# Attention scores from q and k in two parts of a rounded four-byte format, two row halves of TensorE side by side, for three bf16 parts in 75 rows

### What does this kernel compute?

```python
# x: 2 x 1024 x 128, float32; 16 heads of 8, 4 groups of keys and values
q = (x @ Wq).reshape(B, T, 16, 8)
k = (x @ Wk).reshape(B, T, 4, 8)
v = (x @ Wv).reshape(B, T, 4, 8)
k = jnp.repeat(k, 4, axis=2)
v = jnp.repeat(v, 4, axis=2)
scores = jnp.einsum('bqhd,bkhd->bhqk', q, k) * SCALE
weights = jax.nn.softmax(scores, axis=-1)
out = jnp.einsum('bhqk,bkhd->bqhd', weights, v).reshape(B, T, 128) @ Wo
# around it:
x = x + _layernorm(attention(_layernorm(x)))
x = x + _layernorm(experts(_layernorm(x)))   # 32 experts, 4 of them for each token, and a shared one
```

### What does the change do?

Q and k are split into two parts in a rounded four-byte format (float32r). Four products of eight rows and two shift rows make 34 rows. Heads of the first two groups stand in rows 0 to 33, those of the other two in rows 64 to 97, and one score pair is now one matmul of 128 keys by 512 in each half of the rows. What was read back from DRAM lands in float32 and is copied once into float32r tiles: q tile by tile on VectorE, k in four chunks on ScalarE and VectorE. GpSimd and VectorE fill the rows of the shift.

```diff
-QBUFS = 3
+QBUFS = 2
 PV_BANK, ROUTE_BANK, TAIL_BANK = 6, 7, 5
 V_BANK, K_BANK = 6, 7
-NPART = 3
+NPART = 2
 PROD = NPART * HD
 SHIFT0 = NPART * PROD
 STACK = SHIFT0 + NPART
+SIDE = 64
+ROWS = SIDE + STACK
+HALF = GROUPS // 2
+AHEAD = 2
...
-        qsplit = dram("qsplit", [P, NPART, TOK], BF16)
-        ksplit = dram("ksplit", [NPART, CHUNKS, GROUPS * HD, NPART, CH], BF16)
-        shift_dram = dram("shift_dram", [NPART, HEADS * TOK], BF16)
+        qsplit = dram("qsplit", [P, NPART, TOK])
+        ksplit = dram("ksplit", [NPART, CHUNKS, GROUPS * HD, NPART, CH])
+        shift_dram = dram("shift_dram", [NPART, HEADS * TOK])
...
-        kst = sb("kst", [STACK, CHUNKS * GROUPS * CH], BF16)
+        kst = sb("kst", [ROWS, CHUNKS * HALF * CH], F32R)
+        qst = sb("qst", [ROWS, AHEAD, HEADS // 2, P], F32R)
 
         region = sb("region", [P, HEADS * TOK // 2])
-        qst = region[0:STACK, :].bitcast(BF16)
+        qlanded = region[0:ROWS, :]
...
+        klanded = rows[0:ROWS].rearrange("p t j w -> p (t j w)")[:, 0:2 * HALF * CH]
...
                 sp.wait_ge(q_stored[c], 16)
-                for a in range(NPART):
-                    sp.dma_start(qst[a * PROD:(a + 1) * PROD, :].rearrange("p (h n) -> p h n", h=HEADS)[:, :, tokens],
-                                 qsplit.rearrange("(h d) c n -> (d c) h n", d=HD)[:, :, tokens]).then_inc(landed, 16)
+                for side in range(2):
+                    for a in range(NPART):
+                        at = side * SIDE + a * PROD
+                        sp.dma_start(qlanded[at:at + PROD, :].rearrange("p (h n) -> p h n", n=TOK)[:, :, tokens],
+                                     qsplit[side * SIDE:(side + 1) * SIDE].rearrange("(h d) c n -> (d c) h n", d=HD)[:, :, tokens]).then_inc(landed, 16)
...
+                if b:
+                    sp.wait_ge(k_rounded[0], 1)
+                    sp.wait_ge(k_rounded[1], 1)
+                for c in range(2):
+                    for side in range(2):
+                        for a in range(NPART):
+                            at = side * SIDE + a * PROD
+                            sp.dma_start(klanded[at:at + PROD, c * HALF * CH:(c + 1) * HALF * CH].rearrange("p (h n) -> p h n", n=CH),
+                                         ksplit[a, 2 * b + c, side * HALF * HD:(side + 1) * HALF * HD].rearrange("(h d) a n -> (d a) h n", d=HD)).then_inc(k_stacked[b], 16)
...
+            def blank_q(t):
+
+                for side in range(2):
+                    at = side * SIDE + SHIFT0
+                    gp.memset(region[at:at + SHIFT0, :].rearrange("r (h n) -> r h n", n=TOK)[:, :, t * P:(t + 1) * P], 0.0).then_inc(q_blank, 1)
+                    pool.wait_ge(q_blank, 2 * t + side + 1)
+
+            pool.wait_ge(vals_zero, 2)
+            blank_q(0)
...
             def hi_q(c):
 
                 act.wait_ge(q_psum, c + 1)
+                if c == CHUNKS - 1:
+                    act.wait_ge(maxima, CHUNKS + 1)
                 if c >= QBUFS:
                     act.wait_ge(q_stored[c - QBUFS], 16)
-                sc.copy(qparts[:, c % QBUFS, 0, :], banks[:, 2 + c, :]).then_inc(q_hi, 1)
-
-            def mid_q(c):
-
-                act.wait_ge(q_rest, c + 1)
-                sc.copy(qparts[:, c % QBUFS, 1, :], qrest[:, c % 2, :]).then_inc(q_mid, 1)
+                sc.copy(qparts[:, c % QBUFS, 0, :].bitcast(F32R), banks[:, 2 + c, :]).then_inc(q_hi, 1)
 
             def hi_k(b):
 
                 act.wait_ge(qkv_psum, 2 * b + 2)
-                sc.copy(kparts[64 * b:64 * b + 64, 0, :], banks[64 * b:64 * b + 64, K_BANK, :]).then_inc(k_hi, 1)
-
-            def mid_k(b):
-
-                act.wait_ge(k_rest, b + 1)
-                sc.copy(kparts[64 * b:64 * b + 64, 1, :], krest[64 * b:64 * b + 64, :]).then_inc(k_mid, 1)
+                if b:
+                    act.wait_ge(maxima, CHUNKS + BATCH)
+                sc.copy(kparts[64 * b:64 * b + 64, 0, :].bitcast(F32R), banks[64 * b:64 * b + 64, K_BANK, :]).then_inc(k_hi, 1)
...
             hi_q(2)
+            sc.activation(stds[:, 0, :], mvs[:, 0, :, 1], ACT.Exp)
             hi_q(3)
             hi_k(1)
-            sc.activation(stds[:, 0, :], mvs[:, 0, :, 1], ACT.Exp)
-            mid_q(2)
-            mid_q(3)
-            mid_k(1)
+            act.wait_ge(k_blank, 2)
+            act.wait_ge(k_stacked[0], K_STACK)
+            sc.copy(kst[:, 0:HALF * CH], klanded[:, 0:HALF * CH]).then_inc(k_rounded[0], 1)
...
             def score_pair(p):
 
                 t, kt = p // SEG, p % SEG // 2
-                for j in range(2):
-                    g = 2 * (p % 2) + j
-                    keys = (t // KT) * (2 * GROUPS * CH) + (kt // CT * GROUPS + g) * CH + kt % CT * P
-                    asked = qst.rearrange("r (h n) -> r h n", n=TOK)[:, g * REP:(g + 1) * REP, t * P:(t + 1) * P]
-                    for cg in range(P // VW):
-                        last = te.matmul(banks[cg * VW:(cg + 1) * VW, 2 * (p % SBUFS) + j, :].rearrange("p (h n) -> p h n", h=REP),
-                                         kst[:, keys + cg * VW:keys + (cg + 1) * VW], asked, start=True, stop=True)
+                g = p % 2
+                if p % SEG == 0:
+                    pe.wait_ge(q_rounded, t + 1)
+                    if t % KT == 0:
+                        pe.wait_ge(k_rounded[t // KT * 2], 1)
+                if p % (KT * SEG) == SEG // 2:
+                    pe.wait_ge(k_rounded[t // KT * 2 + 1], 1)
+                keys = ((t // KT * 2 + kt // CT) * HALF + g) * CH + kt % CT * P
+                for side in range(2):
+                    rows_of = slice(side * SIDE, side * SIDE + STACK)
+                    last = te.matmul(banks[:, 2 * (p % SBUFS) + side, :].rearrange("p (h n) -> p h n", h=REP),
+                                     kst[rows_of, keys:keys + P], qst[rows_of, t % AHEAD, g * REP:(g + 1) * REP, :], start=True, stop=True)
...
-                                   probs[:, (p - 1 + g // 2) % PBUFS, g % 2 * CH:(g % 2 + 1) * CH],
+                                   probs[:, (p - 1 + g % HALF) % PBUFS, g // HALF * CH:(g // HALF + 1) * CH],
...
-            pe.wait_ge(rows_set, 32)
-            pe.wait_ge(k_stacked[0], N_STACK)
-            pe.wait_ge(q_first, N_STACK)
...
-            def rest_q(c):
+            def low_q(c):
 
                 dve.wait_ge(q_hi, c + 1)
-                if c >= 2:
-                    dve.wait_ge(q_split, c - 1)
-                ve.tensor_tensor(qrest[:, c % 2, :], banks[:, 2 + c, :], qparts[:, c % QBUFS, 0, :], ALU.subtract).then_inc(q_rest, 1)
+                ve.tensor_tensor(qparts[:, c % QBUFS, 1, :].bitcast(F32R), banks[:, 2 + c, :], qparts[:, c % QBUFS, 0, :], ALU.subtract).then_inc(q_split, 1)
...
-            def lo_q(c):
-
-                dve.wait_ge(q_mid, c + 1)
-                ve.tensor_tensor(qparts[:, c % QBUFS, 2, :], qrest[:, c % 2, :], qparts[:, c % QBUFS, 1, :], ALU.subtract).then_inc(q_split, 1)
...
-            def rest_k(b):
+            def low_k(b):
                 rows = slice(64 * b, 64 * b + 64)
                 dve.wait_ge(k_hi, b + 1)
-                ve.tensor_tensor(krest[rows, :], banks[rows, K_BANK, :], kparts[rows, 0, :], ALU.subtract).then_inc(k_rest, 1)
+                ve.tensor_tensor(kparts[rows, 1, :].bitcast(F32R), banks[rows, K_BANK, :], kparts[rows, 0, :], ALU.subtract).then_inc(k_split, 1)
...
+            def round_k(c, done):
+                dve.wait_ge(k_blank, 2)
+                dve.wait_ge(k_stacked[c // 2], K_STACK)
+                ve.tensor_copy(kst[:, c * HALF * CH:(c + 1) * HALF * CH], klanded[:, c % 2 * HALF * CH:(c % 2 + 1) * HALF * CH]).then_inc(done, 1)
+
+            def round_q(t, done=None):
+                dve.wait_ge(q_blank, 2 * (t + 1))
+                dve.wait_ge(q_stacked[t // CT] if t else q_first, Q_STACK)
+                if t >= AHEAD:
+                    dve.wait_ge(scores_ready, (t - AHEAD + 1) * SEG)
+                ve.tensor_copy(qst[:, t % AHEAD], qlanded.rearrange("r (h n) -> r h n", n=TOK)[:, :, t * P:(t + 1) * P]).then_inc(done or q_rounded, 1)
...
+                ve.memset(rows[at:at + SHIFT0].rearrange("p t j w -> p (t j w)")[:, 0:2 * HALF * CH], 1.0).then_inc(k_blank, 1)
...
-            rest_q(0)
+            low_q(0)
             moments_of(3)
             scale_of(3)
             max_q(0)
-            lo_q(0)
-            rest_q(1)
+            low_q(1)
             max_q(1)
-            rest_k(0)
-            lo_q(1)
+            low_k(0)
             max_k(0)
-            lo_k(0)
-            rest_q(2)
+            low_q(2)
             max_q(2)
-            rest_q(3)
             max_q(3)
-            rest_k(1)
             max_k(1)
...
-            lo_q(2)
-            lo_q(3)
-            lo_k(1)
+            low_q(3)
+            low_k(1)
+            round_q(0)
+            round_k(1, k_rounded[1])
...
                 ve.tensor_copy(attT[:, t % CT, :], banks[:, PV_BANK, :]).then_inc(pv_taken, 1)
+                if t + AHEAD < TILES:
```

(139 more changed lines are left out.)

### What does the profiler show before the change?

How to read it: one execution, slowest core, us unless ns; L and a number is a source line. 1 busy time by engine, 2 the same in 40 slices (tenths; PEclk the granted TensorE clock), 3 DMA queues, 4 the chain that set the end, 5 groups by cost and what they waited for, 6 DMA issues and landing times.

```text
span 499.8 us, 10497 instructions
## 1 busy us (share of the span) xinstructions
PE 451.9 (90%) x4227; PEld 228.7 (46%) x4227; DVE 198.2 (40%) x754; ACT 315.3 (63%) x412; POOL 155.0 (31%) x182
## 2 busy tenths in 40 slices
PE   6989999999999999999899887429999999999964
PEld 4432333343434434334344333417777777776521
DVE  5560210007362064624654558303333433433235
ACT  2639999989899898998789764203323323331114
POOL 4000000000105701057101746410656666667400
PEclk8799999999999999999899997759999999999978
DMA  4177869930001100011000126032755656610272
GB/s 110 41 160 161 180 146 317 373 131 2 1 3 34 55 2 3 1 33 48 6 3 5 40 81 198 7 94 71 197 146 146 179 171 191 177 35 23 59 289 85
DMA packets 51403, 50.01 MB, mean 100 GB/s; under 512 B 7415, under 2 KB 43519, under 8 KB 51354
## 3 DMA queue, kind: packets, MB, share of 16 engines
q1 hardware_dynamic: 46746, 43.22, 30.9%
q0 software_dynamic: 4608, 6.11, 3.9%
HBM read 29.64 MB, written 22.82 MB: 105 GB/s over the span
## 4 chain that ended last, share of the span: by engine, by line
PE 80%; DVE 6%; DMA 5%; issue 4%; ACT 3%; POOL 2%; POOLq 0%; SPq 0%; ACTq 0%; DVEq 0%
PE banks L738 22%; PE banks L748 22%; PE banks L924 15%; PE banks L943 8%; PE banks L911 2%; PE banks L761 2%; DMA slots_dram<-rows,slot_u 1%; ACT probs L579 1%; DMA probs<-routed_dram 1%; PE banks L879 1%; PE banks L673 1%; POOL routed_dram L492 1%; POOL slots_dram L483 1%; PE banks L805 1%; PE banks L977 1%
## 5 line engine op out<-in xcount | busy, mean ns | idle before, releaser
L579 ACT ACTIVATE probs<-banks 128x1024 f32<-128x1024 f32 x256 | 238.8, 1089 | 23.7 <-PE banks L738 23.3
L738 PE MATMUL banks<-region,kst 75*32 75x512 bf16 x2048 | 138.1, 382 | 0.6 <-ACT probs L579 0.6
L748 PE MATMUL banks<-probs,vals 128*32 128x512 f32 x1024 | 133.6, 597 | 0.7 <-ACT probs L579 0.6
L492 POOL DMA_INDIRECT routed_dram<-region x80 | 78.2, 977 | 64.1 <-DVE region L1382 44.3
L738 PEld LDWEIGHTS banks<-region,kst 75*32 75x32 bf16 x2048 | 49.2, 95 | 101.8 <-issue 52.2
L483 POOL DMA_INDIRECT slots_dram<-rows,slot_u x64 | 62.7, 980 | 103.3 <-DVE slot_u L1276 85.3
L628 ACT ACTIVATE xnT<-banks 128x320 f32<-128x320 f32 x64 | 28.0, 437 | 83.1 <-PE banks L924 83.1
L924 PE MATMUL banks<-region 128*128 128x320 f32 x256 | 77.4, 446 | 1.8 <-ACT region L620 0.9
L924 PEld LDWEIGHTS banks<-region 128*128 128x128 f32 x256 | 46.9, 194 | 25.6 <-issue 10.5
L1371 DVE TENSOR_TENSOR region<-xnT,banks 128x320 f32<-128x320 f32 x64 | 31.2, 488 | 62.3 <-ACT xnT L628 62.3
L475 POOL COPY rows<-xf 128x512 f32<-128x512 f32 x14 | 8.0, 612 | 140.0 <-DVE xf L1194 138.6
(11 more groups left out here) (185 smaller groups left out, 348.3 us busy)
## 6 DMA issues: line engine op xcount, KB each, us to landing
slots_dram<-blank SPq DMA_DIRECT2D x16, 325.0 KB, 9.7
region<-slots_dram SPq DMA_DIRECT2D x32, 130.0 KB
routed_dram<-zeros SPq DMA_DIRECT2D x16, 256.0 KB, 7.9
region<-L_ffn_wg_dram SPq DMA_DIRECT2D x16, 256.0 KB, 3.6
region<-L_ffn_wu_dram SPq DMA_DIRECT2D x16, 256.0 KB, 3.7
region<-L_ffn_wd_dram SPq DMA_DIRECT2D x16, 256.0 KB, 2.9
region<-qsplit SPq DMA_DIRECT2D x9, 384.0 KB
probs<-routed_dram SPq DMA_DIRECT2D x2, 1024.0 KB, 7.8
```

What stands on the lines that cost most here:

```text
L492: gp.indirect_dma_start(out=routed_dram[:, :], out_offset=bass.IndirectOffsetOnAxis(ap=yrow[:, k % XR, c:c + 1].bitcast(U32), axis=0), in_ ...
L579: sc.activation(probs[:, p % PBUFS, :], banks[:, s:s + 2, :].rearrange("p a n -> p (a n)"), ACT.Exp, scale=SCALE).then_inc(exp_done, 1)
L738: last = te.matmul(banks[cg * VW:(cg + 1) * VW, 2 * (p % SBUFS) + j, :].rearrange("p (h n) -> p h n", h=REP), kst[:, keys + cg * VW:keys + ...
L748: mm = te.matmul(banks[32 * g:32 * g + VW, PV_BANK, :], vals[:, g, (t // KT) * KT + kt, :], probs[:, (p - 1 + g // 2) % PBUFS, g % 2 * CH: ...
```

### How long did it take before?

| | |
|---|---|
| median of 3 runs | 500.62 us (500.54 to 501.4) |
| the profiled execution: time, span | 501.56 us, 499.8 us |
| granted TensorE clock, mean | 0.949 |
| TensorE matmul, busy | 451.9 us (90%) |
| TensorE weight load, busy | 228.7 us (46%) |
| VectorE, busy | 198.2 us (40%) |
| ScalarE, busy | 315.3 us (63%) |
| GpSimd, busy | 155.0 us (31%) |

### What was expected?

The prediction took the stage of scores, exp and weighing as the bound, ScalarE setting the pace once TensorE's scores were halved. 500.6 - 15 (waits) + 1 (beginning) gave about 486.5 us, range 480 to 497.

### What happened to the run time?

The kernel now needs 3.0% more time.

The changed kernel takes 515.75 us (median of 4 runs, 513.14 to 519.66) against 500.82 us: 1.030 of the time before, 95% interval 1.0235 to 1.0371. It is slower by 15 us. The profiled execution of the changed kernel was the longest of the four (519.66 us), so the spans, 517.9 and 499.8 us, differ by more, 18.1 us.

What follows compares the result with a forecast made beforehand.

Steps and rivals of the forecast that it cites:

- The halved score matmuls take about half of 1.15 us from two pairs: Stage of scores, exp and weighing: halved score streaming takes about half of 1.15 us from TensorE's two pairs; ScalarE sets the pace.
- 15 of ScalarE's 17.7 us of waits go: Exp stage: of 17.7 us in 26 ScalarE waits on TensorE, 2 to 3 stay at routing steps; 15 us won.
- The beginning costs 1 us: Before the first score: fills, the fourth q chunk's wait for a store, and rounding copies of k and q; 1 us charged.
- Nothing on the clock: TensorE's clock: the prediction has no term for it and charges no time.
- A tail that only shifts: Tail behind the exps: it shifts with them, with no time of its own charged.
- Slower if the rounded four-byte matmul streams like the plain one: Score matmuls: a pair takes 1.3 to 1.5 us, the stage 330 to 390, the time about 600; slower given 0.12.

### Why was the prediction wrong?

The forecast was 486.5 us, 14 us faster, by a shorter TensorE part in the stage of scores, exp and weighing, with ScalarE as the only limit left. The measured time is 515.8 us. **The main cause is TensorE's clock, with a later start beside it.** The mean granted clock fell to 0.911 to 0.931 of 2.4 GHz, from 0.946 to 0.968 in 25 executions of the kernel before. The changed kernel spends three stretches of the exp stage at 1.2 GHz, 44 to 60, 256 to 268 and 296 to 306 us, where the kernel before had one of some 4 us. By the two traces the first tile is 4.7 us longer and the last six tiles 6.7; the start costs 7.9 us; the nine tiles between give back 2.7 us and the tail takes 1.5. With the late idle gaps filled by six idle products (matmuls whose result is not used), the clock stayed at 2.4 GHz there, the last six tiles fell from 109.5 to 99.6 us and the time to 506.0. With a third q buffer and a short general branch as well, the clock was at 2.4 GHz through the whole stage and the kernel took 494.7 us, 0.984 of the time before. The late cost varies: in two traced executions of kernels changed only at the start, the last six tiles took 105.3 us, 2.5 more than before the change and not 6.7.

- *The halved score matmuls take about half of 1.15 us from two pairs.* Mis-sized. The matmul streams fast and the halves overlap: two pairs of scores go from 0.86 to 0.66 us. But the weighing behind them goes from 0.86 to 0.99, and TensorE's pace from 1.72 to 1.65 us per two pairs. The forecast took the length of a group of pipelined matmuls, with its tail, for its cost. Why the weighing takes longer was not isolated; a score matmul's weights now load in 183 ns (median) instead of 95.
- *15 of ScalarE's 17.7 us of waits go.* Wrong. ScalarE waited 28.8 us for scores after the change. In nine tiles at full clock 2.7 us came back, and with the third buffer, the short branch and the filled gaps together ScalarE still waits 14.8 us. It was 23.3 before, of which 5.6 lay at the start.
- *The beginning costs 1 us.* Wrong, it cost 7.9. The forecast named the store that the fourth q chunk waits for, but gave it no time: it is issued at 33.55 us behind twelve loads and takes 7.6 us more. It also overlooked that the general branch had been unrolled, and that jumping over it costs TensorE 4.6 us instead of 1.4. With the third buffer alone the first exp moved from 45.3 to 42.7 us; with the short branch and the filled gaps too it came at 34.2, 3 us ahead of the kernel before.
- *Nothing on the clock.* Wrong, and the step behind the main cause: the forecast charged nothing for it, and it cost 4.7 us in the first tile and 6.7 in the last six. All terms were taken at 2.4 GHz, from a trace in which the clock was 1.00 for nearly the whole stage. At 1.2 GHz TensorE's two pairs took 3.01 us in the first tile (49.85 to 52.86), where ScalarE needs 1.85, so TensorE set the pace there.
- *A tail that only shifts.* Nearly right: 204.0 us before, 205.5 after.
- *Slower if the rounded four-byte matmul streams like the plain one.* The time did end on that side, but not this way: the scores of two pairs last 0.73 us from first start to last end, where this rival has 1.03 us for a single pair.

Why the clock stays down longer is shown in part. One more score matmul per pair in four tiles made it worse (552 us, at 1.2 GHz from 264 to 335 us); the same kernel with 64 rows in each half instead of 34 was at 2.4 GHz there and took 519 us. So how many rows a matmul uses counts. It is not the whole: with 64 rows and no repeated matmul, the first tile recovered its time (16.9 us), but the clock was down for some 10 us after each late gap, and the last six tiles took 107.9 us, no less than the 105.3 to 109.5 with 34 rows. Nor may idle time be the whole: with nine idle products for four ahead of the first score, in the one traced execution (519.87 us, where four others took some 512.4), TensorE did not wait longer than 0.65 us from those products on, and yet the clock fell at about 50 us and the first tile took 19.9 us. What else lowers the clock is open. Filling the same gaps in the kernel before was not tried.

The Trainium skill, "TensorE: Matmul & The Clock Gate", section "HAM oscillation — how this bites in real kernels", says that a TensorE that waits too long between its work starts the next piece throttled. The trace agrees: after 4.61 us idle the idle products took 6.57 us for 3.70. Its section "What's actually happening" says that activity releases the throttle, by how busy TensorE has been. The trace does not agree: with the repeated score matmul TensorE was busy for 69.66 of 71 us, in matmuls, with no wait over 1.34 us, and the clock stayed at 0.50. The measurement decides.

### What carries over to other kernels?

A change that makes TensorE's matmuls smaller must be judged with the granted clock at hand: look for the idle gaps that the stage already has, and fill them with idle products, in both kernels, before the time is compared. One trace is not enough for what a gap costs, as the stretch at the lower clock varies between executions. Take the price of a group of matmuls from the distance between the starts of successive groups where nothing waits, not from the group's own length. When a buffer is taken away, follow the transfer that frees it to the place where it is issued in its queue; a wait of 16.83 us stood behind one buffer.

### What did the runs show of the hardware?

- Rows in use bear on the clock. With 34 rows in each half and a repeated matmul the clock was 0.50 for 71 us of busy matmuls; with 64 rows and the same instructions it was 1.00. Without the repeated matmul, 64 rows left some 10 us at the lower clock after each late gap.
- In one traced execution the clock fell with no long wait just before: with nine idle products ahead of the scores it was 1.00 from 42 to 50 us and then fell to 0.50, with no wait over 0.65 us since those products began.
- A branch that is not taken costs time by its length: TensorE's idle time at it was 4.4 to 5.1 us over 512 unrolled matmuls, 1.08 us over 32, and 1.37 us over the loop before.
- A float32r matmul of 34 rows and 512 columns, two at once in two halves of the rows, goes at 0.66 us for four of them, weight loads included (2.4 GHz).
- Two idle gaps of 2.65 and 2.36 us cost 9.9 us of the last six tiles (109.5 to 99.6 us when filled), twice their own length; in two other executions, with gaps of the same length, they cost 5.7 us (105.3 us).
